# Two blocks of a two-layer transformer kernel joined into one: the front and the attention stream follow each other on each engine

**Trace summary.** One profiled execution on the slowest core, in us unless ns is written; L12 is line 12 of the kernel. 1 busy time (PEld: TensorE's weight loads), 2 busy tenths in 40 slices (PEclk: granted clock), 3 DMA queues, 4 the chain that ended last, 5 costly groups with the idle time before them and its releaser, 6 DMA issues.

```text
span 778.3 us, 17258 instructions
## 1 busy us (share of the span) xinstructions
PE 693.7 (89%) x6195; PEld 352.1 (45%) x6195; DVE 321.4 (41%) x919; ACT 637.6 (82%) x686; POOL 371.4 (48%) x547
## 2 busy tenths in 40 slices
PE   4888399899999999999999999889898885999984
PEld 2555233334344444434434433333333364999981
DVE  3888500011522523252252358211230063577765
ACT  2444589999999999999999999999999943556631
POOL 3566223334433433433443335878888433566640
PEclk9999689999999999999999999999999998999997
DMA  7154334434347245434523422344453039232337
GB/s 193 77 198 160 123 114 149 146 95 151 119 146 218 85 138 174 141 108 143 175 63 117 154 89 75 118 134 152 154 167 98 23 96 260 65 87 81 90 120 235
DMA packets 67278, 101.77 MB, mean 131 GB/s; under 512 B 10217, under 2 KB 40938, under 8 KB 67064
## 3 DMA queue, kind: packets, MB, share of 16 engines
q1 hardware_dynamic: 61600, 91.61, 37.6%
q0 software_dynamic: 4320, 8.53, 3.2%
q10 hardware_dynamic: 1272, 0.53, 0.3%
HBM read 58.93 MB, written 42.16 MB: 130 GB/s over the span
## 4 chain that ended last, share of the span: by engine, by line
PE 50%; ACT 23%; issue 9%; DMA 3%; SPq 2%; DVE 0%; POOL 0%; ACTq 0%; DVEq 0%; POOLq 0%
ACT probs_a L1668 22%; PE psum L1889 20%; PE psum L1872 12%; PE psum L1325 8%; PE psum L1333 3%; DMA xs_a<-slots 2%; DMA gate<-y 1%; PE psum L1918 1%; PE psum L1897 1%; PE psum L1907 1%; PE psum L1911 1%; PE psum L1316 1%; SPq L992 1%; SPq L994 1%; PE psum L1354 0%
## 5 line engine op out<-in xcount | busy, mean ns | idle before, releaser
L1668 ACT ACTIVATE probs_a<-psum 128x1536 f32<-128x1536 f32 x384 | 526.0, 1561 | 3.0 <-PE psum L1872 1.9
L1485 POOL TENSOR_SCALAR_AFFINE_SELECT probs_a<-probs_a 128x512 f32<-128x512 f32 (+1 forms) x320 | 169.9, 556 | 256.2 <-ACT probs_a L1668 256.1
L1872 PE MATMUL psum<-q_op,k_op 32*128 32x512 f32 (+3 forms) x1536 | 195.7, 415 | 36.8 <-ACT probs_a L1668 25.1
L1889 PE MATMUL psum<-probs_a,v_hi 128*32 128x512 f32 (+3 forms) x2048 | 225.3, 523 | 0.8 <-ACT probs_a L1668 0.6
L1872 PEld LDWEIGHTS psum<-q_op,k_op 32*128 32x128 f32 x1536 | 95.3, 184 | 247.9 <-ACT probs_a L1668 192.8
L1698 DVE COPY ctx_out_a<-psum 128x512 f32<-128x512 f32 x32 | 22.1, 690 | 225.8 <-PE psum L1889 225.8
L1200 POOL DMA_INDIRECT y<-y_a,xs_a x71 | 71.8, 1011 | 55.8 <-ACT y_a L1230 26.0
L1889 PE MATMUL psum<-probs_a,v_lo 128*32 128x512 f32 (+3 forms) x1024 | 89.8, 445 | 1.2 <-POOL probs_a L1485 0.4
L1325 PE MATMUL psum<-xsT_a,w_up_a 128*128 128x128 f32 x568 | 78.2, 281 | 1.8 <-ACT xsT_a L1217 1.1
L1889 PEld LDWEIGHTS psum<-probs_a,v_hi 128*32 128x32 f32 x2048 | 47.4, 108 | 55.3 <-issue 35.6
L1325 PEld LDWEIGHTS psum<-xsT_a,w_up_a 128*128 128x128 f32 x568 | 69.8, 194 | 5.4 <-issue 2.1
(11 more groups left out here) (191 smaller groups left out, 604.4 us busy)
## 6 DMA issues: line engine op xcount, KB each, us to landing
q_op<-q_parts SPq DMA_DIRECT2D x64, 256.0 KB
k_op<-k_parts SPq DMA_DIRECT2D x128, 128.0 KB
slots<-empty_row SPq DMA_DIRECT2D x12, 396.0 KB, 3.4
xs_a<-slots SPq DMA_DIRECT2D x18, 264.0 KB, 2.9
ctx<-ctx_out_a SPq DMA_DIRECT2D x128, 36.0 KB
q_parts<-parts_q_f SPq DMA_DIRECT2D x8, 512.0 KB, 3.5
k_parts<-parts_k_f SPq DMA_DIRECT2D x8, 512.0 KB, 2.7
q_parts<-parts_q_a SPq DMA_DIRECT2D x16, 256.0 KB, 2.7
```

The source lines that it names most:

```text
L1485: ins = nc.gpsimd.affine_select(out=v, in_=v, compare_op=ALU.is_ge, fill=0.0, base=0, pattern=[[0, n], [1, P]], channel_multiplier=-1)
L1668: nc.scalar.activation(probs[:, at:at + EXP_BANKS], ps_s[n % SBUFS], ACT.Exp, scale=scale[n // (B * GC)]).then_inc(exp_done, 1)
L1872: ins = nc.tensor.matmul(ps_s[n % SBUFS][:, i, col:col + w], head(k_op[(bb * HG + g) % OPS], j, kt * P, P), head(q_op[(bb * HG + g) % OPS] ...
L1889: ins = nc.tensor.matmul(ps_o[32 * j:32 * j + 32, q0 - half * CH:q0 - half * CH + w], v[:, kt, j, :], probs[:, (G * s + j) % SLOTS, col:co ...
```

**Starting point.**

| | us |
|---|---|
| median of 3 runs | 777.52 (776.96 to 777.55) |
| profiled execution, its own time | 780.04 |
| span of the profile | 778.3 |
| ACT busy | 637.6 (82%) |
| PE busy | 693.7 (89%) |
| POOL busy | 371.4 (48%) |
| DVE busy | 321.4 (41%) |

**Computes.**

```python
x = L0_attn_x                                   # (4, 1024, 128)
xn = _layernorm(x)
q, k, v = split(xn @ w_qkv.T)                   # q, k: rope, rmsnorm, norm weight
s = softmax(causal(q k^T / sqrt(8))) v @ w_out.T
g = silu(xn @ ternary(w).T * alpha + bias)
x = x + s * g
xn = _layernorm(x)
s = softmax(causal(xn Wq^T (xn Wk^T)^T / sqrt(256))) (xn Wv^T) @ Wo.T + bo
g = silu(top-2-of-8 experts, gated, of xn)
x = x + s * g
```

**Modification.** Both blocks become one. `front_first` no longer opens a block; it returns the five engine programs, and each engine calls its front program first and its stream program right behind it. What the barrier gave is given by waits on single semaphores: PE's first scores wait for the last `norm_done` of the front; the first operand load of the second batch and the clearing of the row buffers wait until the parts are stored; the stores of v and gate wait for the four Silu passes. The buffers `normed` and `parts` of the front move to the end of its allocation. POOL's clearing of the eight row buffers moves from the start of the stream to chunk 28. The front's semaphores are cleared at the end of the kernel.

```diff
         unused = []
-        front_first(nc, a, bank, locals(), sb, sem)
+        front = front_first(nc, a, bank, locals(), sb, sem)
...
             load_operands(sp, 0, b, b, parts_dram, env["q_op"], env["k_op"], env["op_loaded"])
-    for w in range(2):
-        for r in range(PARTS):
-            sp.wait_ge(parts_stored[w][r], 16 * (B + 1))
...
+Front = namedtuple("Front", "counters stored norm_done gate_made sync gpsimd scalar vector tensor")
...
-        normed = [halves(f"normed_{w}") for w in "qk"]
...
-        parts = [sb(f"parts_{w}", [P, PARTS, T], F32) for w in "qk"]
...
         spread_host = sb("spread_host", [P, 2, P], F32)
+        normed = [halves(f"normed_{w}") for w in "qk"]
+        parts = [sb(f"parts_{w}", [P, PARTS, T], F32) for w in "qk"]
...
-        release(nc, env)
-        block = st.enter_context(nc.Block())
+        gate_made = sem("gate_made")
...
-        @block.sync
-        def _(sp):
+        def sync_program(sp):
...
-                nc.scalar.activation(gate[:, at], gate[:, at], ACT.Silu)
-
-        @block.vector
-        def _(dve):
+                nc.scalar.activation(gate[:, at], gate[:, at], ACT.Silu).then_inc(gate_made, 1)
+
+        def vector_program(dve):
...
-    env["unused"].extend(counters)
+    return Front(counters, parts_stored, norm_done, gate_made, sync_program, gpsimd_program, scalar_program, vector_program,
+                 tensor_program)
...
         @block.gpsimd
         def _(pool):
-            for i in range(ROW_BUFS):
-                ins = nc.gpsimd.memset(row[i][:], 0.0)
...
+            front.gpsimd(pool)
+
+            def prepare_rows():
+
+                for w in range(2):
+                    for r in range(PARTS):
+                        pool.wait_ge(front.stored[w][r], 16 * (B + 1))
+                for i in range(ROW_BUFS):
+                    ins = nc.gpsimd.memset(row[i][:], 0.0)
...
+                if n == 28:
+                    prepare_rows()
...
         def _(sp):
+            front.sync(sp)
...
+                if layer == 0 and b == 1 and g == 0:
+                    for w in range(2):
+                        for r in range(PARTS):
+                            sp.wait_ge(front.stored[w][r], 16 * (B + 1))
...
                     b = off // 12
+                    sp.wait_ge(front.gate_made, B)
                     sp.dma_start(env["v_saved"][b], v_all[:, b * T:(b + 1) * T]).then_inc(saved, 16)
...
         def _(sc):
+            front.scalar(sc)
...
         def _(dve):
+            front.vector(dve)
...
         def _(pe):
+            front.tensor(pe)
...
+                if n == 0:
+                    pe.wait_ge(front.norm_done, (B + 1) * 2 * HALVES)
```

More of the change, by code:

```diff
@@ L20 @@
+from collections import namedtuple
 import numpy as np
@@ L375, in _, with gpsimd_program @@
             store_and_prefetch(sp, parts, env, 0, hi_done, lo_done, parts_stored)
-        @block.gpsimd
-        def _(pool):
+        def gpsimd_program(pool):
             for w in range(2):
@@ L426, in keep_transposed, with scalar_program @@
                 nc.scalar.copy(xnT[u][:], psT[u][:]).then_inc(xnT_ready, 1)
-        @block.scalar
-        def _(sc):
+        def scalar_program(sc):
             for dst, src in ffn_loads:
@@ L575, in _, with tensor_program @@
                 batch(b, b < B - 1)
-        @block.tensor
-        def _(pe):
+        def tensor_program(pe):
             pe.sem_inc(norm_done, NQ)
@@ L1376, in rest @@
     psum = env["psum"]
+    front = env["front"]
+    counters.extend(front.counters)
     scale = (float(D) ** -0.5, float(T) ** -0.5)
@@ L1452, in repeat @@
         def repeat():
+            counters.remove(last.stored)
             nc.clear_and_free_semaphores(list(counters))
             free = [c.num for c in counters]
-            counters.clear()
+            counters[:] = [last.stored]
             def again_sem(name):
@@ L1469, in _ @@
         def _(pool):
-            for i in range(ROW_BUFS):
-                ins = nc.gpsimd.memset(row[i][:], 0.0)
[L1472 to L1475, removed]
+            front.gpsimd(pool)
[5 more added lines that the diff above has]
+                    ins = nc.gpsimd.memset(row[i][:], 0.0)
+                ins.then_inc(row_cleared, 1)
+                nc.gpsimd.memset(minus_half[:], -0.5).then_inc(row_cleared, 1)
+                nc.gpsimd.iota(places[:, :, :, 0], [[TOPK, NT], [1, TOPK]], base=0, channel_multiplier=Y_ROWS).then_inc(row_cleared, 1)
+                pool.wait_ge(row_cleared, 3)
             def mask(s):
```

**Outcome.** Run time went down by 0.88%.

| | before | after |
|---|---|---|
| median of 11 runs each | 779.08 us | 772.21 us |
| ratio, 95% interval | | 0.9912 (0.9897 to 0.9927) |
| span of the profiled execution | 778.3 us | 772.0 us |
| end of DVE's last split of the front | 88.34 us | 88.18 us |
| first exponential | 94.05 us | 86.96 us |

A forecast was written before the change was run, and what follows sets the result against it. The prediction took the stream to be bound by ACT, whose 384 exponentials take 526.0 us; 777.5 less 6.9 us gained at the first exponential gave 770.6 us, with a range of 768.3 to 773.0.

The forecast's parts named there:

- ACT would go from its last Silu through a table load of 1.28 us into the first exponential: Front to stream on ACT: Silu ends at 85.83, load takes 1.28, first exponential starts at about 87.1 us.
- The forecast gain at that point: At the first exponential: start moves from 94.05 to 87.1 us, a gain of 6.9 us.
- the rest slides along unchanged: After the first exponential: the whole remainder, tied to chunk counts, slides forward by what that exponential gains, 6.9 us.
- the moved clearing of the row buffers and the longer clearing of semaphores at the end give back a few tenths: Row buffers amid POOL's masks, semaphores at the kernel's end: these clearings may give back a few tenths of a us.
- The way to a slower end named in the forecast: PE in the stream: lower clock for one more 19.5 us slice loses 9 us, time about 779.5; chance of slower 0.03.

**Why the prediction was right.**

The main cause: the attention stream is bound by ACT's 384 exponentials (526.0 us of work in the 529.2 us from the start of the first to the end of the last, in the kernel before), so the time moves with the start of the first one, and that start had been held by the landing of the last stores to DRAM, for which only the operands of the second batch and the clearing of the row buffers wait in the changed kernel. With one wait for these stores put back in front of the first scores, and nothing else, the kernel took 778.9 us against 778.92 of the kernel before; the whole gain was gone.

- The forecast that ACT would go from its last Silu through a table load of 1.28 us into the first exponential, at about 87.1 us: it started at 86.96. The forecast gain at that point, 6.9 us, measured 7.09 in the profiles, or 6.93 from the end of the front's last split. The Trainium skill, "ScalarE: Activation LUTs", section "What ACT_TABLE_LOAD costs", puts a switch of tables at about 2.66 us, 1.28 of load and 1.38 of drain; here the load of 1.28 is all there is between the last Silu (ends 85.65) and the first exponential, and the measurement decides.
- The forecast that the rest slides along unchanged: this step missed by a little in the profile. ACT waited for PE 0.82 + 1.13 + 1.14 us in the first chunks, where the kernel before has 0.81 + 1.14; of 7.09 us gained at the first exponential 5.88 were left at the last. The medians moved by 6.87 us all the same; runs of one kernel differ by more than one such wait (770.69 to 775.49 us for the kernel after), so that the forecast gain was met to within 0.1 us is luck. One execution of each kernel was profiled, and whether every run of the kernel after has the third wait is not shown.
- The forecast that the moved clearing of the row buffers and the longer clearing of semaphores at the end give back a few tenths: neither shows a cost. The row buffers are cleared before the next exponential that POOL has to mask is there (POOL still waits 0.52 us for it), and from the last exponential to the end of the span it takes 154.6 us against 155.0 before. With the row buffers cleared at the start of the stream, behind the stores, the kernel took 775.64 us against 772.21, as POOL's first mask came 6.72 us after the front's last split instead of 1.65 us; ACT's waits for PE grew from 3.09 to 5.30 us.
- The way to a slower end named in the forecast was that PE, without the pause, would be held at its lower clock for a further stretch of 19.5 us, at a price of 9. It did not come about: the stretch at the lower level did not grow, but ran from about 84 us to between 104 and 105 in the kernel before and from between 83 and 84 to between 100 and 101 in the kernel after. What moved is the stream, of which some 15 us now run at the lower level (from the first scores at 85.45) and some 12 did before (from 92.78). The price was also too high. It took PE's lost half to be the kernel's loss; ACT bounds there, and what reached it in the 15 us was 3.09 us of waits. With matmuls of no use put where PE idles, the clock stayed up and these waits were gone.
- The time, 770.6 us forecast and 772.21 measured, differs by the starting point: 777.52 us in the three runs that the forecast set out from, 779.08 in eleven.

The share of a meeting as such: with all five engines meeting behind the front, but without any wait for the stores, the kernel took 775.2 us, 3.0 more than without a meeting. About half of the loss of the block boundary (3.7 of 6.9 us) is therefore had back by moving the wait for the stores, with the clearing of the row buffers moved as well, and the rest came only with each engine going on by itself. The two shares, 6.7 for the stores and 3.0 for the meeting, overlap and do not add up to 6.9: the meeting was over at 87.36 us, and where the stores are awaited PE stands until 92.38 in any case.

**What to carry to other kernels.**

Look at a boundary between stages for what ends last there, and ask who needs it: here the last thing was the landing of stores that the next stage reads only a batch later. Replace the boundary by waits of the single consumers on the data, and then search for everything else that stood behind the same wait: buffers that lie over those of the stage before (the row buffers), and work of another engine that a chain of waits carries to the engine that bounds (masks to products to scores to exponentials). A gain at the start of a stream can be read from two timeline rows, and if the bounding engine stays the same it arrives in the end, less what that engine waits for more in the stream (here 7.09 us at the first exponential and 5.88 at the last).

**What the runs showed of the hardware.**

In the kernel after PE was idle from 81.9 to 85.45 us. The granted clock fell from 1.0 to 0.5 (2.4 to 1.2 GHz) between 83 and 84 us and stayed there well into the stream, though PE was busy for 8.00 of the 8 us from 92 to 100: it came back between 100 and 101 us. In the kernel before, with PE idle from 82.05 to 92.78 us, it fell at about 84 us and came back between 104 and 105. The busy time of PE with the granted clock behind the count of matmuls, for the kernel before and then for the kernel after:

```profile
103.00:104.00 1.00, 1.00 (x9) 0.50 0.00 0
104.00:105.00 1.00, 1.00 (x15) 0.74 0.00 0
105.00:106.00 1.00, 1.00 (x18) 1.00 0.00 0
```

```profile
98.00:100.00 2.00, 2.00 (x21) 0.50 0.09 37
100.00:101.00 1.00, 1.00 (x12) 0.67 0.00 0
101.00:104.00 3.00, 3.00 (x35) 1.00 0.00 0
```

A gap of 3.58 us in PE's work (the kernel after) was followed by three waits of ACT for PE, and so was one of 10.59 us (the stores awaited again), while one of 10.73 us (the kernel before) was followed by two. So how many chunks wait is not set by the length of the gap alone; what sets it is not shown. The Trainium skill, "TensorE: Matmul & The Clock Gate", section "What's actually happening", says that the clock is set by how busy PE has been of late and has two levels; the traces agree, with 0.5 and 1.0 as the only levels around the start of the stream away from a change, and with no fall there once PE was kept busy. The 11 runs of the kernel after have spans from 768.9 us at a mean granted clock of 0.983 to 773.6 at 0.977: the seven runs with a mean of 0.982 or more all have spans of at most 771.2 us, the four at 0.979 or less of at least 771.4. No run shows which of the two is the cause.
